# Gates of three transformer layers: repeated for their tokens by DMA instead of by one-hot products

## The chip, the cores and the metric

One core of one Trainium2 chip. The metric is device microseconds of one execution, the median of several runs. The kernel before takes 492.88 us (median of 3 runs, 492.77 to 495.61).

## The reference

Input x has 32 sequences of 32 tokens with 144 features (1,024 rows), and there is one condition vector of 144 features for each sequence. Four blocks follow one another: a transformer layer (L0), a second one with normalised queries and keys (L1), a rotation (L2), and a third transformer layer (L3). Here the three transformer layers are called layers 0, 1 and 2. Each layer computes

```
ada = silu(c) @ W_ada + b_ada                  # one row of 6 x 144 per sequence
shift1, scale1, gate1, shift2, scale2, gate2 = split(ada, 6)
h = layernorm(x) * (1 + scale1) + shift1
x = x + gate1 * attention(h)                   # 16 heads of 9 features
h = layernorm(x) * (1 + scale2) + shift2
x = x + gate2 * (gelu(h @ W1 + b1) @ W2 + b2)  # 576 hidden features
```

The two gates belong to a sequence, so the same row of 144 numbers multiplies all 32 tokens of it. The rotation block makes, from the same condition, one skew-symmetric 64 x 64 matrix A per sequence and its exponential, and an orthonormal basis of a 144 x 64 matrix (a QR decomposition), and rotates x within that basis. All is 32-bit floating point.

## The kernel before, in words

**Tiles.** x lies in SBUF as eight tiles of 128 rows (`x[P, T, D]`, T = 8), four sequences to a tile: sequence 4t + b stands in partitions 32b to 32b + 31 of tile t. The gates are needed in that same form: `gates[P, NB, T, 2, D]`, for each layer n and tile t two rows of 144 in every partition.

**Order.** There is no planner: each engine has one program written out by hand, in order, and engines wait for one another on counting semaphores. An instruction that waits holds all later ones of its engine. For each layer n the programs go through modulation, projections (`project_qkv`), an attention pipeline over the eight tiles in stages st, and the MLP (`fc1`, ten products, then `fc2`, eight). Layer 0's attention uses its own path ("heads"), in ATT0 = 14 stages.

**The pair chain.** The QR decomposition is a serial elimination on a 64-row matrix, two columns at a step (`chain(steps)`, 67 steps in all). In a step TensorE broadcasts two rows into PSUM (`bcast_rows`, L283), VectorE runs some ten small instructions on them (`two_rows`, L744 to L772, its last one L771) and releases TensorE's next step. The steps are laid between other work: three in each stage of layer 0's attention, one in the fc1 products i < 2 and i >= 5, one after each fc2 product.

**The matrix exponential.** In stage 2 of layer 0, `rotation_generators` makes the generators on TensorE (L356), ScalarE copies them out to `vsb` (L1324, semaphore v_sb), and SP stores them to a scratch tensor in DRAM in eight pieces (L244) and reads them back in another layout into `EG` (L248, semaphore ld_v). In stage 4 VectorE waits for ld_v (L1092), multiplies by a sign pattern (L1093), and the exponential's products (`expm`, L368) start from there.

**The gates.** `gates_by_sequence(n)` makes layer n's two gates as 32 rows of 288 on TensorE and ScalarE copies them to `gsb` in SBUF (L1169, semaphore gseq_sb): layer 0 in stage 2, layers 1 and 2 in stage 3. Then they are repeated for the tokens. For each layer and tile, `spread_gates(i)` (L337 to L347) multiplies `gsb` with a 32 x 128 slice of a matrix of zeros and ones, `spread_seq`, which puts row 4t + b into partitions 32b to 32b + 31 of a PSUM bank, and ScalarE's `gates_by_token` (L1310 to L1314) copies the bank into `gates`. There are 24 of these, each of which the trace records as two TensorE instructions:

```python
pe.matmul(ps[:, SPREAD_BANK[i], 0:2 * D], spread_seq[:, t * P:(t + 1) * P],
          gsb[:, i // T, :], start=True, stop=True).then_inc(gate_ps, 1)
```

Layer 0's eight stand together in stage 4 (L622 to L626). The sixteen of layers 1 and 2 stand in layer 0's `fc1`, one or two behind each of its ten products (L686 to L688). `gates` of layers 1 and 2 can't be written before stage 2, because the first half of the generators' weights (`rotw0`) lies in the same memory until then. VectorE reads the gates in `gate1` (L1061) and `gate2` (L1070).

**GpSimd.** It adds the gated results to x (`add_delta`, L1383), makes the reciprocal deviations (`ln_rstd`), and behind layer 0's attention clears `vexp` (L1454), the memory in which `gsb`, `spread_seq` and `vsb` lie; it waits for the last spread product for that (L1452).

**SP's queue.** All loads but three small ones are issued by SP, in program order: in front, the inputs; then, once the first gates are made (L234, L235), the third ada weights and layer 0's weights (L236 to L238); then the generators' bounce (L240 to L248); then layer 1's weights (L249 to L251).

Of the kernel before, what the change touches and what calls it, by code (L numbers as in the profile page):

```python
# [8 lines left out]
F32 = mybir.dt.float32  # L9
# [4 lines left out]
P = 128  # L14
# [40 lines left out]
def fused_blocks(nc, x_in, cond_t, ada_w, qkv_w, proj_w, fc1_w, fc2_w, qk_gb, rot_w, p_in, pt_in,  # L55
                 eye, head_mask, below, seq_mask, skew, pair_mask, out):
    with ExitStack() as ctx:
# [94 lines left out]
        spread_seq = vexp[:].rearrange("p a b c -> p (a b c)")[0:SEQ, 1024:1024 + T * P]  # L152
# [3 lines left out]
        z_rot, y_rot = probs, probsT  # L156
        v_dram = nc.dram_tensor("v_scratch", (R, SEQ, R), F32, kind="Internal").ap()
# [9 lines left out]
        gseq_ps, gseq_sb, gate_ps, gate_sb = sem("gseq_ps"), sem("gseq_sb"), sem("gate_ps"), sem("gate_sb")  # L167
# [35 lines left out]
        SPREAD_BANK = [5 + i % 2 if i < T else i % 2 for i in range(NB * T)]  # L203
# [13 lines left out]
        def _(sp):  # L217
# [9 lines left out]
            sp.dma_start(spread_seq, seq_mask).then_inc(ld_const, 16)  # L227
# [11 lines left out]

            for r in range(2):  # L240
                sp.wait_ge(v_sb, r + 1)
                for q in range(B):
                    i0 = (r * B + q) * 8
                    sp.dma_start(v_dram[i0:i0 + 8].rearrange("i b j -> b i j"),  # L244
                                 vsb[32 * q:32 * q + 32, r].rearrange("b (i j) -> b i j", i=8)).then_inc(st_v, 16)
            sp.wait_ge(st_v, 16 * 2 * B)
            for p in range(2):
                sp.dma_start(EG[R * p:R * p + R, 1], v_dram[:, p:SEQ:2, :]).then_inc(ld_v, 16)  # L248
            sp.dma_start(wq[0:KR, 1], qkv_w[1]).then_inc(ld_wq[1], 16)  # L249
# [16 lines left out]
        def _(pe):  # L266
# [70 lines left out]
            def spread_gates(i):  # L337

                pe.wait_ge(gseq_sb, i // T + 1)

                if i >= T + 2:
                    pe.wait_ge(gate_sb, i - 1)
                elif 2 <= i < T:
                    pe.wait_ge(gate_sb, i - 1)
                t = i % T
                pe.matmul(ps[:, SPREAD_BANK[i], 0:2 * D], spread_seq[:, t * P:(t + 1) * P],  # L346
                          gsb[:, i // T, :], start=True, stop=True).then_inc(gate_ps, 1)  # L347


# [31 lines left out]
            def expm(e, steps):  # L381
# [5 lines left out]
                elif e == 1:  # L387
                    pe.wait_ge(ex_act, 1)
                    pe.wait_ge(gate_sb, T)
# [21 lines left out]
            def ln_transpose(i, h):  # L411
# [4 lines left out]
                if i == 2:  # L416
                    pe.wait_ge(gate_sb, NB * T)
# [51 lines left out]
            for n in range(NB):  # L469
# [139 lines left out]
                def beside_heads(st):  # L609

                    if st == 2:
                        pe.wait_ge(ld_const, 16 * 5)
                        pe.wait_ge(qkv_sb, T)
                        gates_by_sequence(0)
                        modulation(1)
                        rotation_generators(0)
                        rotation_generators(1)
                    elif st == 3:
                        gates_by_sequence(1)
                        modulation(2)  # L620
                        gates_by_sequence(2)
                    elif st == 4:  # L622
                        pe.wait_ge(gseq_sb, NB)
                        pe.wait_ge(ada_sb, NB)
                        for i in range(T):
                            spread_gates(i)  # L626
# [44 lines left out]
                def fc1(h):  # L671
                    pe.wait_ge(mod_done, 4 * n + 2 + h + 1)
                    for m in range(MC):
# [12 lines left out]
                        if n == 0:  # L686
                            for j in range(2 * T * i // (2 * MC), 2 * T * (i + 1) // (2 * MC)):
                                spread_gates(T + j)  # L688
# [21 lines left out]
        def _(v):  # L710
# [205 lines left out]
            for n in range(NB):  # L916
# [134 lines left out]
                def gate1(t):  # L1051
                    v.wait_ge(pr_ps, T * n + t + 1)
                    if n == 0 and t == 0:
                        v.wait_ge(gate_sb, T)
                    if t >= 4:
                        v.wait_ge(x_mid, T * n + t - 3)
                    elif n:
                        v.wait_ge(x_end, T * n)
                    if n == 1 and t == 0:
                        v.wait_ge(gate_sb, T * NB)  # L1060
                    v.tensor_tensor(delta[:, t % 4, :], ps[:, O_BANK[n], 0:D], gates[:, n, t, 0, :],  # L1061
                                    ALU.mult).then_inc(gated1, 1)
# [19 lines left out]
                def beside_heads(st):  # L1082

                    if st == 2:
                        v.wait_ge(ld_const, 16 * 5)
# [74 lines left out]
        def _(a):  # L1160
# [41 lines left out]
            for n in range(NB):  # L1202
# [109 lines left out]
                def gates_by_token(i):  # L1312
                    a.wait_ge(gate_ps, i + 1)
                    a.copy(gates[:, i // T, i % T].rearrange("p g f -> p (g f)"),  # L1314
                           ps[:, SPREAD_BANK[i], 0:2 * D]).then_inc(gate_sb, 1)

                for st in range(0 if n else ATT0):
# [7 lines left out]
                    elif st == 3:  # L1325
                        gates_by_sequence(1)
                        gates_by_sequence(2)
                    elif st == 4:
                        for i in range(T):
                            gates_by_token(i)  # L1330
# [18 lines left out]
                for i in range(2 * MC):  # L1349
# [7 lines left out]
                    if n == 0:  # L1357
                        for j in range(2 * T * i // (2 * MC), 2 * T * (i + 1) // (2 * MC)):
                            gates_by_token(T + j)
# [3 lines left out]
        def _(g):  # L1363
# [27 lines left out]
            for n in range(NB):  # L1391
# [3 lines left out]
                if n == 0:  # L1395
# [17 lines left out]
                    g.wait_ge(ld_const, 16 * 5)  # L1413
# [35 lines left out]
                if n == 0:  # L1449

                    g.wait_ge(st_v, 16 * 2 * B)
                    g.wait_ge(gate_ps, T * NB)  # L1452
# [76 lines left out]
```

## Time and profile before

| | |
|---|---|
| median of 3 runs | 492.88 us |
| profiled execution | 493.31 us |
| its span, first to last instruction | 491.5 us |
| mean granted TensorE clock | 0.812 of 2.4 GHz |
| TensorE busy | 382.4 us (78%) |
| VectorE busy | 297.7 us (61%) |
| ScalarE busy | 130.1 us (26%) |
| GpSimd busy | 96.9 us (20%) |
| DMA traffic | 11.12 MB, 23 GB/s over the span |

No engine is busy all the time, and the shares are averages over stages with different limits: the time is set by a chain that goes back and forth between TensorE (55% of the chain that ended last) and VectorE (32%). The DMA engines are full in the first 25 us and nearly idle after 86 us, but for two short loads of weights. The granted clock of TensorE has two levels here, 1.00 (2.4 GHz) and 0.50 (1.2 GHz).

### The profile page before, as it was taken

The numbers are of one execution on the slowest core, as the hardware profiler recorded it, in microseconds if no ns is written. First come the engines' busy times: TensorE is split into PE (matmuls) and PEld (weight loads), VectorE is DVE, ScalarE is ACT, GpSimd is POOL, SyncE is SP. The second block draws the span as 40 slices with busy tenths as digits, with TensorE's granted clock in tenths as the row PEclk, the third lists the DMA queues.
The fourth block names the chain that finished last, engine by engine and source line by source line (L and its number), as shares of the span: only waits on it lengthen the run. The fifth ranks groups of instructions, "written<-read, shape, count | busy, mean of one in ns | idle before, by whom it ended". The sixth has DMA issues, their size and how long they took to land.

```text
span 491.5 us, 12296 instructions
## 1 busy us (share of the span) xinstructions
PE 382.4 (78%) x5105; PEld 260.0 (53%) x5105; DVE 297.7 (61%) x1144; ACT 130.1 (26%) x246; POOL 96.9 (20%) x173
## 2 busy tenths in 40 slices
PE   3677889877779686579978756876899577987796
PEld 3543537577769675434466423553357443555346
DVE  6746715789985865764688578866521545475501
ACT  1011110222012220313400157842212016663130
POOL 7420001101141101010062182013011204052103
PEclk9998755558555875979995795999999576899899
DMA  8900057000000000000001100000000000000001
GB/s 182 209 13 0 6 146 149 1 3 6 3 4 5 3 3 3 3 1 0 0 3 53 44 0 0 3 2 1 1 0 3 0 0 1 1 3 1 2 0 48
DMA packets 9479, 11.12 MB, mean 23 GB/s; under 512 B 5272, under 2 KB 7968, under 8 KB 9104
## 3 DMA queue, kind: packets, MB, share of 16 engines
q1 hardware_dynamic: 8220, 9.67, 8.7%
q10 hardware_dynamic: 1204, 0.66, 0.7%
q8 instruction: 40, 0.66, 0.6%
q14 instruction: 15, 0.12, 0.1%
HBM read 9.22 MB, written 1.11 MB: 21 GB/s over the span
## 4 chain that ended last, share of the span: by engine, by line
PE 55%; DVE 32%; issue 6%; ACT 4%; POOL 2%; POOLq 0%; DVEq 0%; ACTq 0%
PE ps L270 12%; PE ps L271 10%; PE ps L368 6%; PE ps L283 5%; PE ps L698 4%; PE ps L346 3%; PE ps L567 3%; PE ps L431 2%; DVE fcol L768 2%; DVE xn L893 2%; DVE xmT L914 1%; DVE xmT L913 1%; DVE Pm L756 1%; PE ps L356 1%; DVE piv L752 1%
## 5 line engine op out<-in xcount | busy, mean ns | idle before, releaser
L1383 POOL TENSOR_TENSOR x<-x,delta 128x144 f32<-128x144 f32 x48 | 25.6, 534 | 141.7 <-DVE delta L1061 80.0
L270 PE MATMUL ps<-xmT,w 128*128 128x512 f32 (+1 forms) x60 | 34.4, 656 | 11.5 <-DVE xmT L914 11.5
L283 PE MATMUL ps<-W,ident 64*64 64x66 f32 x128 | 19.6, 295 | 23.2 <-DVE W L771 22.8
L1407 POOL TENSOR_SCALAR kexp<-qkv,m 128x144 f32<-128x144 f32 x16 | 12.4, 786 | 113.4 <-DVE vexp L1036 105.2
L698 PE MATMUL ps<-w,hT 128*128 128x144 f32 (+1 forms) x240 | 34.7, 304 | 0.0
L1355 ACT ACTIVATE hT<-ps 128x512 f32<-128x512 f32 (+1 forms) x30 | 17.9, 596 | 61.0 <-PE ps L271 61.0
L270 PE MATMUL ps<-wq,xmT 128*128 128x432 f32 x48 | 28.7, 686 | 6.6 <-issue 2.9
L698 PEld LDWEIGHTS ps<-w,hT 128*128 128x128 f32 (+1 forms) x240 | 32.3, 201 | 2.2 <-issue 2.0
L1436 POOL COPY vexp<-qkv 32x144 f32<-32x144 f32 x64 | 24.0, 375 | 45.8 <-ACT qkv L1243 42.1
L271 PE MATMUL ps<-xmT,w 128*128 128x512 f32 (+1 forms) x60 | 32.4, 623 | 0.0
L283 PEld LDWEIGHTS ps<-W,ident 64*64 64x64 f32 x128 | 14.2, 189 | 34.1 <-DVE W L771 28.7
L283 PE MATMUL ps<-M,ident 64*64 64x64 f32 (+31 forms) x128 | 14.6, 235 | 16.4 <-DVE M L771 16.4
L271 PE MATMUL ps<-wq,xmT 128*128 128x432 f32 x48 | 26.4, 639 | 0.0
L1070 DVE TENSOR_TENSOR delta<-ps,gates 128x144 f32<-128x144 f32 x24 | 7.4, 306 | 31.4 <-PE ps L698 31.2
L1284 ACT ACTIVATE probs<-probs 128x512 f32<-128x512 f32 (+1 forms) x24 | 13.5, 561 | 48.0 <-DVE probs L1000 48.0
L283 PEld LDWEIGHTS ps<-M,ident 64*64 64x64 f32 x128 | 11.1, 149 | 28.3 <-DVE M L771 24.0
L996 DVE TENSOR_REDUCE rowmax<-ps 128x16 f32<-128x512 f32 (+1 forms) x24 | 14.1, 586 | 18.5 <-PE ps L567 18.5
L781 DVE TENSOR_SCALAR SG<-ps 64x1 f32<-64x1 f32 x32 | 4.8, 149 | 33.8 <-PE ps L283 33.6
L1243 ACT COPY qkv<-ps 128x432 f32<-128x432 f32 x16 | 8.1, 518 | 59.4 <-PE ps L271 59.4
L775 DVE RECIPROCAL RD<-ps 64x1 f32<-64x1 f32 x32 | 4.9, 154 | 29.7 <-PE ps L283 29.6
L567 PE MATMUL ps<-kexp,qT 72*32 72x256 f32 x256 | 20.9, 457 | 2.2 <-ACT qT L1262 1.4
L270 PEld LDWEIGHTS ps<-xmT,w 128*128 128x128 f32 (+1 forms) x60 | 9.3, 187 | 23.3 <-DVE xmT L914 12.0
(191 smaller groups left out, 856.0 us busy)
## 6 DMA issues: line engine op xcount, KB each, us to landing
w<-fc_w_dram SPq DMA_DIRECT2D x6, 360.0 KB, 6.0
hT<-ada_w_dram SPq DMA_DIRECT2D x3, 540.0 KB, 6.8
gates<-rot_w_dram SPq DMA_DIRECT2D x1, 1280.0 KB, 13.9
wq<-qkv_w_dram SPq DMA_DIRECT2D x3, 270.0 KB, 6.8
EF<-rot_w_dram SPq DMA_DIRECT2D x1, 640.0 KB, 16.4
EG<-rot_w_dram SPq DMA_DIRECT2D x1, 640.0 KB, 18.1
x<-x_in_dram ACTq DMA_DIRECT2D x1, 576.0 KB, 8.2
out_dram<-x SPq DMA_DIRECT2D x2, 288.0 KB, 2.4
```

The costliest lines, as they stand in the source:

```text
L270: pe.matmul(dst, lhs(0, k0), rhs(0, k0), start=True, stop=False)
L271: return pe.matmul(dst, lhs(1, k1), rhs(1, k1), start=False, stop=True)
L283: mm = pe.matmul(ps[0:R, 7, ROW2 * i:ROW2 * i + stop - k], ident[0:R, k + i:k + i + 1].to_broadcast([R, R]), src[:, k:stop], start=True, s ...
L346: pe.matmul(ps[:, SPREAD_BANK[i], 0:2 * D], spread_seq[:, t * P:(t + 1) * P], gsb[:, i // T, :], start=True, stop=True).then_inc(gate_ps, 1)
L368: mm = pe.matmul(ps[row, banks[m // 8], (m % 8) * R:(m % 8 + 1) * R], lhs(row, m), rhs(row, m), start=True, stop=True)
L567: mm = pe.matmul(ps[TOK * b:TOK * b + TOK, t % 2, c * 256:(c + 1) * 256], qT[0:C, c, t * P + b * TOK:t * P + (b + 1) * TOK], kexp[0:C, p % ...
L698: mm = pe.matmul(ps[:, FC2_BANK[t % 2], 0:D], hT[0:rows, m, t * P:(t + 1) * P], w2[0:rows, s, m, :], start=m == 0, stop=m == MC - 1)
L996: v.tensor_reduce(rowmax[:, t % 2, :], s, AX.X, ALU.max).then_inc(max_done, 1)
L1284: a.activation(p, p, ACT.Exp, scale=DH ** -0.5).then_inc(exp_done, 1)
L1355: a.activation(hT[0:rows, m, HTOK * h:HTOK * (h + 1)], ps[0:rows, 4 + i % 2, :], ACT.Gelu if n < 2 else ACT.Gelu_apprx_tanh).then_inc(gelu ...
L1383: g.tensor_tensor(x[:, t, :], x[:, t, :], delta[:, t % 4, :], ALU.add).then_inc(done, 1)
L1436: link(g.tensor_copy(dst, src))
```

## The change

The 32 x 128 products and the 24 copies are dropped, and with them the matrix `spread_seq`, its load, the PSUM banks of the spread and the semaphores gate_ps and gate_sb. Instead SP stores each layer's `gsb[:, n, :]` (32 rows of 1,152 bytes) to a DRAM scratch tensor and reads it back with four loads a layer, one for each 32-partition group b. In such a load the source has a stride of 0 over the 32 tokens, so each partition gets the eight rows of its sequences 4t + b, one behind the other.

The pair for layer 0 stands in SP's program in front of the generators' bounce. The stores and loads for layers 1 and 2 stand behind the bounce's read-back and in front of layer 1's weights. VectorE's `gate1` waits at each layer's first tile for the four loads of that layer. GpSimd's clearing of `vexp` waits for the three stores instead of the last spread product. TensorE's expm(1) waits for gseq_sb and ada_sb instead of gate_sb, since it uses PSUM banks 5 and 6.

```diff
@@ SP
-            sp.dma_start(spread_seq, seq_mask).then_inc(ld_const, 16)
...
+            def store_gates(n):
+                sp.wait_ge(gseq_sb, n + 1)
+                sp.dma_start(gate_dram[n], gsb[:, n, :]).then_inc(st_gates[n], 16)
+
+            def load_gates(n):
+
+                sp.wait_ge(st_gates[n], 16)
+                for b in range(B):
+                    rows = bass.AP(gate_dram.tensor, gate_dram.offset + (n * SEQ + b) * 2 * D,
+                                   [[0, TOK], [B * 2 * D, T], [1, 2 * D]])
+                    sp.dma_start(gates[TOK * b:TOK * b + TOK, n].rearrange("p t g f -> p t (g f)"),
+                                 rows).then_inc(ld_gates[n], 16)
+
+            store_gates(0)
+            load_gates(0)
             for r in range(2):
                 sp.wait_ge(v_sb, r + 1)
...
                 sp.dma_start(EG[R * p:R * p + R, 1], v_dram[:, p:SEQ:2, :]).then_inc(ld_v, 16)
+            for n in range(1, NB):
+                store_gates(n)
+            for n in range(1, NB):
+                load_gates(n)
             sp.dma_start(wq[0:KR, 1], qkv_w[1]).then_inc(ld_wq[1], 16)
@@ TensorE
-            def spread_gates(i):
-
-                pe.wait_ge(gseq_sb, i // T + 1)
-
-                if i >= T + 2:
-                    pe.wait_ge(gate_sb, i - 1)
-                elif 2 <= i < T:
-                    pe.wait_ge(gate_sb, i - 1)
-                t = i % T
-                pe.matmul(ps[:, SPREAD_BANK[i], 0:2 * D], spread_seq[:, t * P:(t + 1) * P],
-                          gsb[:, i // T, :], start=True, stop=True).then_inc(gate_ps, 1)
...
                 elif e == 1:
                     pe.wait_ge(ex_act, 1)
-                    pe.wait_ge(gate_sb, T)
+                    pe.wait_ge(gseq_sb, NB)
+                    pe.wait_ge(ada_sb, NB)
                     pair_products(EX1, mat(A2), mat(A), steps)
...
-                if i == 2:
-                    pe.wait_ge(gate_sb, NB * T)
...
-                    elif st == 4:
-                        pe.wait_ge(gseq_sb, NB)
-                        pe.wait_ge(ada_sb, NB)
-                        for i in range(T):
-                            spread_gates(i)
...
-                        if n == 0:
-                            for j in range(2 * T * i // (2 * MC), 2 * T * (i + 1) // (2 * MC)):
-                                spread_gates(T + j)
@@ VectorE
                 def gate1(t):
                     v.wait_ge(pr_ps, T * n + t + 1)
-                    if n == 0 and t == 0:
-                        v.wait_ge(gate_sb, T)
+                    if t == 0:
+                        v.wait_ge(ld_gates[n], 16 * B)
...
-                    if n == 1 and t == 0:
-                        v.wait_ge(gate_sb, T * NB)
@@ ScalarE
-                def gates_by_token(i):
-                    a.wait_ge(gate_ps, i + 1)
-                    a.copy(gates[:, i // T, i % T].rearrange("p g f -> p (g f)"),
-                           ps[:, SPREAD_BANK[i], 0:2 * D]).then_inc(gate_sb, 1)
...
@@ GpSimd
                     g.wait_ge(st_v, 16 * 2 * B)
-                    g.wait_ge(gate_ps, T * NB)
+                    for st in st_gates:
+                        g.wait_ge(st, 16)
                     g.wait_ge(rstd_ready, 4)
                     link(g.memset(vexp[:], 0.0))
```

## Rows read from the trace of the kernel before

**Rows 1.** Chain of waits of the whole span: its shares by line.

```profile
...
by line: PE ps L270 11.6%; PE ps L271 9.9%; PE ps L368 6.2%; issue 5.6%; PE ps L283 4.8%; PE ps L698 4.1%; PE ps L346 3.2%; PE ps L567 2.7%; PE ps L431 2.2%; DVE fcol L768 1.8%; DVE xn L893 1.7%; DVE xmT L914 1.5%; DVE xmT L913 1.4%; DVE Pm
...
```

**Rows 2.** Timeline, TensorE, layer 0 stage 4: start, duration, instruction, count, idle before and releaser.

```profile
...
90.12 2.28 PE L346 MATMUL ps<-vexp 32*128 32x288 f32 x4
...
98.85 0.70 PE L283 MATMUL ps<-W,ident 64*64 64x66 f32 x4
...
```

**Rows 3.** Chain of waits, first MLP: start us, duration us, what.

```profile
...
221.75 0.68 PE ps L346 x2
...
225.14 1.16 PE ps L346 x4
...
```

**Rows 4.** Timeline, VectorE, the same stage 4.

```profile
...
95.01 0.67 DVE L1036 STREAM_TRANSPOSE vexp<-kexp 128x320 f32<-128x320 f32 x1
99.59 0.16 DVE L775 RECIPROCAL RD<-ps 64x1 f32<-64x1 f32 x1 [3.91 <-PE ps L283]
...
101.17 1.23 DVE L1093 TENSOR_TENSOR EG<-EG,sgn 128x1024 f32<-128x1024 f32 x1
...
```

**Rows 5.** Timeline, TensorE, first MLP's first product.

```profile
...
218.25 0.42 PE L283 MATMUL ps<-M,ident 64*64 64x34 f32 x4
...
222.35 1.07 PE L431 MATMUL ps<-ident,xn 128*72 128x128 f32 x8
...
231.17 0.41 PE L283 MATMUL ps<-M,ident 64*64 64x32 f32 x4
...
246.75 0.41 PE L283 MATMUL ps<-M,ident 64*64 64x22 f32 x4
...
```

**Rows 6.** Timeline, VectorE, the same stretch.

```profile
...
220.99 1.15 DVE L893 TENSOR_SCALAR xn<-x,mv,rstd 128x144 f32<-128x144 f32 x4
...
233.55 0.24 DVE L771 SCALAR_TENSOR_TENSOR M<-Pm,fcol,M 64x30 f32<-64x30 f32 x1
...
```

**Rows 7.** Timeline, TensorE, first MLP's second product.

```profile
...
252.14 0.40 PE L283 MATMUL ps<-M,ident 64*64 64x18 f32 x4 [0.93 <-DVE M L771]
...
259.97 0.60 PE L283 MATMUL ps<-M,ident 64*64 64x12 f32 x4 [0.78 <-DVE M L771]
...
263.56 0.60 PE L283 MATMUL ps<-M,ident 64*64 64x10 f32 x4 [0.29 <-DVE M L771]
...
```

**Rows 8.** Timeline, SP's DMA issues, after the weights of layer 0.

```profile
...
61.12 0.90 SPq L238 DMA_DIRECT2D w<-fc_w_dram  x2
68.42 5.34 SPq L244 DMA_DIRECT2D v_scratch<-vexp  x8
75.13 1.28 SPq L248 DMA_DIRECT2D EG<-v_scratch  x2
...
```

**Rows 9.** Timeline, ScalarE: the gates' copies out of PSUM, layers 0 and 2.

```profile
...
60.23 0.39 ACT L1169 COPY vexp<-ps 32x288 f32<-32x288 f32 x1 [7.12 <-PE ps L271]
...
84.80 0.39 ACT L1169 COPY vexp<-ps 32x288 f32<-32x288 f32 x1 [5.65 <-PE ps L271]
...
```

**Rows 10.** DMA issues: out<-in, count, KB each, median us to landing.

```profile
...
w<-fc_w_dram SPq DMA_DIRECT2D x6, 360.0 KB, 6.0
...
v_scratch<-vexp SPq DMA_DIRECT2D x8, 64.0 KB, 1.8
EG<-v_scratch SPq DMA_DIRECT2D x2, 256.0 KB, 5.7
...
```

**Rows 11.** Windows: us; busy PE, PEld, DVE, ACT, POOL (instructions); clock; DMA share; GB/s.

```profile
...
60.00:64.00 4.00, 4.00 (x33) 3.88 (x32) 0.62 (x4) 0.39 (x1) 0.00 (x0) 0.50 0.66 155
254.00:258.00 4.00, 2.46 (x20) 2.19 (x21) 3.32 (x22) 0.00 (x0) 0.75 (x2) 1.00 0.00 0
...
340.00:364.00 24.00, 21.32 (x64) 8.57 (x65) 11.37 (x58) 5.54 (x10) 1.26 (x2) 1.00 0.00 0
...
```

**Rows 12.** Timeline, TensorE: two pauses marked issue.

```profile
...
116.81 0.23 PE L513 MATMUL ps<-kexp,qkv 32*32 32x16 f32 x1 [2.10 <-issue]
...
272.32 1.78 PE L270 MATMUL ps<-wq,xmT 128*128 128x432 f32 x2 [2.85 <-issue]
...
```

More of the change, by code:

```diff
@@ L55, in fused_blocks @@
 def fused_blocks(nc, x_in, cond_t, ada_w, qkv_w, proj_w, fc1_w, fc2_w, qk_gb, rot_w, p_in, pt_in,
-                 eye, head_mask, below, seq_mask, skew, pair_mask, out):
+                 eye, head_mask, below, skew, pair_mask, out):
     with ExitStack() as ctx:
@@ L156, in fused_blocks @@
         z_rot, y_rot = probs, probsT
+        gate_dram = nc.dram_tensor("gate_scratch", (NB, SEQ, 2 * D), F32, kind="Internal").ap()
         v_dram = nc.dram_tensor("v_scratch", (R, SEQ, R), F32, kind="Internal").ap()
@@ L166, in fused_blocks @@
         silu_done, ones_set, ada_ps, ada_sb = sem("silu_done"), sem("ones_set"), sem("ada_ps"), sem("ada_sb")
-        gseq_ps, gseq_sb, gate_ps, gate_sb = sem("gseq_ps"), sem("gseq_sb"), sem("gate_ps"), sem("gate_sb")
+        gseq_ps, gseq_sb, st_gates = sem("gseq_ps"), sem("gseq_sb"), [sem(f"st_gates{n}") for n in range(NB)]
+        ld_gates = [sem(f"ld_gates{n}") for n in range(NB)]
         v_ps, v_sb = sem("v_ps"), sem("v_sb")
@@ L202, in fused_blocks @@
         QKV_BANK = [[4 + t % 3 if t < QKV_FIRST[n] else 7 for t in range(T)] for n in range(NB)]
-        SPREAD_BANK = [5 + i % 2 if i < T else i % 2 for i in range(NB * T)]
         O_BANK = (2, 3, 3)
@@ L611, in beside_heads @@
                     if st == 2:
-                        pe.wait_ge(ld_const, 16 * 5)
+                        pe.wait_ge(ld_const, 16 * 4)
                         pe.wait_ge(qkv_sb, T)
@@ L1084, in beside_heads @@
                     if st == 2:
-                        v.wait_ge(ld_const, 16 * 5)
+                        v.wait_ge(ld_const, 16 * 4)
                         v.tensor_scalar(kscale[:], kmask[:], gb[:, 2:3], None, ALU.mult)
@@ L1327, in _ @@
                         gates_by_sequence(2)
-                    elif st == 4:
-                        for i in range(T):
-                            gates_by_token(i)
                     for e in EXPM_AT.get(st, ()):
@@ L1356, in _ @@
                                  ACT.Gelu if n < 2 else ACT.Gelu_apprx_tanh).then_inc(gelu_done, 1)
-                    if n == 0:
-                        for j in range(2 * T * i // (2 * MC), 2 * T * (i + 1) // (2 * MC)):
-                            gates_by_token(T + j)
         @block.gpsimd
@@ L1412, in _ @@
                     g.memset(vb[:], 0.0)
-                    g.wait_ge(ld_const, 16 * 5)
+                    g.wait_ge(ld_const, 16 * 4)
                     for i in range(2):
@@ L1514 @@
         "below": -(np.arange(R)[:, None] > np.arange(R)[None]).astype(f),
-        "seq_mask": np.repeat(np.eye(SEQ, dtype=f), TOK, axis=1),
         "skew": (np.concatenate([ij, ij]) * scale).astype(f),
```

1 line of the change is left out of this document (removed).

## The prediction

> **What bounds the kernel now.** I read the chain of waits first, for the share of the line that goes. The one-hot products stand in it with 3.2% [rows 1], 15.7 us of 491.5. They sit in two places: eight for layer 0 between 90.12 and 98.85 [rows 2], and sixteen for layers 1 and 2 spread over the first MLP, where the chain has six pieces of 1.16 us and four of 0.68 us, 9.7 us in sum (one of each kind in [rows 3]). ScalarE's copies overlap TensorE and don't hold the chain. Whoever stops here forecasts 15.7 us less. So I read both places in the timelines of TensorE and VectorE and asked what is late next. In both, TensorE shares the time with another serial thing, the pair chain of the 64-column elimination: L283 on TensorE, about a dozen small VectorE instructions, L283 again. When the spread goes, that round trip stands behind it.
>
> **Layer 0's eight products.** TensorE does them between two chain steps. VectorE is done with the earlier step, and with the split of values behind it, at 95.01 + 0.67 = 95.68; then it sits 3.91 us until TensorE's step of 98.85 reaches it at 99.59 [rows 2, 4]. Without the products TensorE issues that step before VectorE is free, so VectorE goes on at 95.68, and everything behind (the skew product of 101.17, exponential step 0) comes 3.91 us earlier, not the 8.73 us from 90.12 to 98.85. Late next is VectorE's own queue. Taken: **3.9 us**; ends 0 (if something else holds the step) and 8.7.
>
> **The sixteen in the first MLP.** Up to its second half's transpose 3 us of products go, but that transpose, issued at 222.35, needs VectorE's normalisation, which ends at 220.99 + 1.15 = 222.14 behind a chain step of its own [rows 5, 6]. It gains 0.2 us; the rest turns into waiting for VectorE. Between it and the chain step of 231.17 stand two more groups of 1.16 us [rows 3, 5], where TensorE waits for nothing else: 2.3 us. From 231.17 to 246.75 there are five intervals with a chain step each, 15.58 us [rows 5]. The round trip of a step is 2.62 us to VectorE's end at 233.55 + 0.24, and some 0.06 back: 2.68 us [rows 5, 6]. TensorE's own work in an interval without the spread, two products of 0.95 us and a step of 0.34, is 2.24 us and fits inside. Check: in the MLP's second product, where no spread stands, three intervals from 252.14 to 259.97 take 2.61 each [rows 7]. So 5 x 2.67 = 13.35 us, 2.2 us less. Place sum: 0.2 + 2.3 + 2.2 = **4.7 us**; ends 0.2 and 9.7.
>
> **ScalarE and GpSimd.** The 24 gate copies are worth nothing by themselves: they filled gaps in which ScalarE waited for TensorE. GpSimd's clearing of the value buffer waited for the last spread; it now waits for three stores and for its own rstd_ready, so it runs in front of the MLP instead of behind it. Behind it stand the residual adds of the second product, needed only by the fifth gate multiply, which the chain paces. Worth 0, and if that cover were gone at most the length of one add.
>
> **What is added.** Three stores of 37 KB and twelve loads, each 32 rows x 8 x 1,152 bytes = 295 KB, 1.18 MB a layer. SP's part for layer 0 is put ahead of the rotation's stores. SP ends its weight issues at 61.12 + 0.90 = 62.02 [rows 8]; the gates are in SBUF since 60.23 + 0.39 [rows 9], so the store issues at once. Its data are behind 1.4 MB of weights: it lands between 64.3 (1.8 us, as the other stores) and about 68 (the weights' 6.0 us from 61.6, and a little) [rows 8, 10]. I take 68.5, and four issues of 0.46 to 0.64 us give 70.8. The rotation's eight stores, issued from 68.42 to 73.76, now go from 70.8 to 74.6. Their data queue behind 1.18 MB of gates. Nearest rates: the weights, 1.4 MB from 60.3 to 67.6, 190 GB/s; and the read-back of the rotation, 512 KB in 256-byte pieces in about 6.8 us, 77 GB/s [rows 8, 10]. That is 6.2 or 15.3 us from 68.9; pieces of 1,152 bytes are nearer to the weights' rows, I take 7. The stores land at 77 (slow end 86), two read-back issues (1.28) and 5.7 us make 84 (slow end 93). The read-back is wanted at 101.17 - 3.91 = 97.26 [rows 4]. Cost **0** at both ends, with a cover of 4 to 13 us; if it is gone, every us later is a us of the end, since VectorE waits in order with the elimination and the attention queued behind L1092. Layer 0's first gate multiply comes two stages after that, and its loads land before the read-back: 0. Layers 1 and 2: their last gates are ready at 84.80 + 0.39 [rows 9], and eight loads (2.36 MB) and the next layer's weights behind them end by 130 even at 77 GB/s; those weights are first used at 272 [rows 12], the gates later still: 0. SP's fifteen issues at about 0.5 us hold nobody else. The dropped 128 KB mask load ends no wait: 0.
>
> **The clock.** In the second product the granted clock is still 1.00 from 254 to 258, though TensorE works 2.46 of 4 us, and then falls; an interval grows from 2.61 to 3.59 us (259.97 to 263.56) [rows 7, 11]. My sum takes the old pattern, shifted. The Trainium skill (TensorE: Matmul & The Clock Gate, section on why this matters for kernels) ties the lower level to idle gaps between bursts, which would leave rival B no place; the trace agrees in part only, since 60 to 64 is fully busy at 0.50 [rows 11].
>
> **Sum.** 3.9 + 4.7 = 8.6 us off the profiled execution's 493.31 is 484.7. That execution lies 0.4 above the median of 492.88, so against the median 484.3. A measurement of this kernel can't tell 1% (4.9 us) from no change: faster is below 488.0, slower above 497.8.
>
> **Rivals.**
> A. *All of it comes back*, since the chain is weaker than I read: 492.9 - 15.7 = 477.2. For it, the chain of waits; against, VectorE's 3.91 us of idle and the round trip. Chance 0.07.
> B. *The clock falls earlier.* TensorE, less busy in the MLP, loses 1.00 before the second product: six intervals at 0.8 to 1.0 us more give back 5 to 6 us, 489.7. For it, the fall at 260 after thin work; against, the second layer's first MLP product stays at 1.00 with 2.7 us of idle in 24 [rows 11]. Chance 0.13.
> C. *Slower: the gates' loads hold up the rotation's bounce*, at VectorE's wait for the read-back (L1092). The point: the stores behind the loads must land by 90, so the loads must be done by about 88.4, 60 GB/s; at 42 GB/s the gain is gone; below 35 GB/s the kernel is slower by over 1%. At 30 GB/s (39 us, 20 late) it takes 504. For it, all 32 partitions of a load read the same eight rows of DRAM, which no row of the trace shows; against, the slowest transfer seen makes 77 GB/s with far smaller pieces. Chance 0.06. The Trainium skill (DMA: Bandwidth & Descriptors, section on latency and other measured facts) reports 103 instead of 207 GB/s for copies whose rows lie at certain wide pitches; no run here shows such a halving, and by an estimate from it the loads would still be in time.
> D. *Instruction fetches wait behind the 2.36 MB* that now move while TensorE runs its many small products. Prices: stalls marked "issue" of 2.10 us, and of 2.85 us beside a load of weights [rows 12]. Two of them: 489. Chance 0.06.
> E. *The change does less than it says*: in one of the two places another wait ends with the removed one and nothing moves: 488 to 489. Chance 0.05.
>
> **Numbers.** The forecast, 480 to 488, has 0.63. The range 479 to 490 adds B, D and E, and leaves out A, C and a little of the others. Faster 0.78 (forecast, A, and parts of B, D and E), same 0.16, slower 0.06.
>
> **What would show it.** Right: no L346 records; VectorE's idle in front of the chain step after the split of values near 0, and the skew product at 97; in the first MLP chain intervals of 2.6 to 2.7 us with TensorE idle 0.4 before each, an idle of about 1.5 us before the second half's transpose, and the stage of 35 us near 30. Wrong: an idle of VectorE ended by the read-back, L270 and L271 at half speed between 216 and 240, or new "issue" idles between 85 and 115. The forecast fails most easily at the clock's pattern, which is copied and not derived.

## Result: half of the forecast gain, and where the rest went

The changed kernel takes 491.52 us, the kernel before beside it 494.65 us (medians of 20 executions each). The ratio is 0.9914, 95% interval 0.9886 to 0.9942: some 4.3 us less (2.9 to 5.6), where 8.6 were forecast. By the medians it is 3.1 us. A ratio leaves out executions in a slow state (over 1.5% above their kernel's fastest), while a median counts them all. A second timing of the same kernel gave 0.9952 (0.9911 to 0.9992). The profiled execution took 491.87 us, its span is 489.9 us at a mean granted clock of 0.794.

The page of its profile, busy time by engine and the chain of waits by engine and line:

```profile
PE 370.3 (76%) x5057; PEld 255.2 (52%) x5057; DVE 297.8 (61%) x1144; ACT 120.7 (25%) x222; POOL 96.9 (20%) x173
...
PE 53%; DVE 34%; issue 6%; ACT 4%; POOL 2%; DMA 0%; SPq 0%; POOLq 0%; DVEq 0%; ACTq 0%
PE ps L288 10%; PE ps L289 9%; PE ps L373 7%; PE ps L694 5%; PE ps L301 5%; PE ps L435 3%; PE ps L571 2%; DVE fcol L764 2%; DVE xn L889 2%; DVE Pm L752 2%; DVE piv L748 2%; DVE RD L782 2%; DVE xmT L910 2%; DVE xmT L909 1%; DVE W L767 1%
```

The spread's 3.2% of [rows 1] is gone from the chain, and with it the 24 products and the 24 copies. DMA and SP have no share; to see what came instead one has to go to the places. **Place one**, layer 0's chain steps (VectorE of the changed kernel, the same stretch as [rows 4]; start, duration, instruction, idle before):

```profile
94.34 0.67 DVE L1032 STREAM_TRANSPOSE vexp<-kexp 128x320 f32<-128x320 f32 x1
94.87 0.14 DVE L771 RECIPROCAL RD<-ps 64x1 f32<-64x1 f32 x1
...
96.58 1.23 DVE L1087 TENSOR_TENSOR EG<-EG,sgn 128x1024 f32<-128x1024 f32 x1
```

The idle of 3.91 us in front of the chain step is gone. The skew product stands at 96.58 where 97.26 was forecast; 0.67 us of that is a head start which this execution already had at the 20th chain step (92.46 against 93.13), so the place itself gives 3.92 us. **Place two**, the first MLP (TensorE, the stretch of [rows 5]):

```profile
216.84 0.42 PE L301 MATMUL ps<-M,ident 64*64 64x34 f32 x4 [0.37 <-DVE M L767]
...
220.79 1.07 PE L435 MATMUL ps<-ident,xn 128*72 128x128 f32 x8 [1.62 <-DVE xn L889]
...
227.28 0.41 PE L301 MATMUL ps<-M,ident 64*64 64x32 f32 x4
...
229.96 0.41 PE L301 MATMUL ps<-M,ident 64*64 64x30 f32 x4 [0.35 <-DVE M L767]
...
240.87 0.41 PE L301 MATMUL ps<-M,ident 64*64 64x22 f32 x4 [0.88 <-DVE M L767]
```

From the step with 34 columns to the one with 22 it was 246.75 - 218.25 = 28.50 us and is 240.87 - 216.84 = 24.03: 4.5 us less. **The transfers** (SP's issues; the list of DMA issues with KB each and median us to landing; SP's waits: us, times, longest):

```profile
61.39 0.43 SPq L241 DMA_DIRECT2D gate_scratch<-vexp  x1
67.36 1.80 SPq L249 DMA_DIRECT2D gates<-gate_scratch  x4
69.21 5.37 SPq L258 DMA_DIRECT2D v_scratch<-vexp  x8
77.15 1.28 SPq L262 DMA_DIRECT2D EG<-v_scratch  x2
...
84.91 4.39 SPq L249 DMA_DIRECT2D gates<-gate_scratch  x8
89.33 0.49 SPq L267 DMA_DIRECT2D wq<-qkv_w_dram  x1
...
90.39 0.98 SPq L269 DMA_DIRECT2D w<-fc_w_dram  x2
```

```profile
gates<-gate_scratch SPq DMA_DIRECT2D x12, 288.0 KB, 6.1
...
v_scratch<-vexp SPq DMA_DIRECT2D x8, 64.0 KB, 4.9
EG<-v_scratch SPq DMA_DIRECT2D x2, 256.0 KB, 4.5
```

```profile
SPq L249 <- DMA gate_scratch<-vexp: 5.5, 1, 5.5
```

The rotation's read-back is issued at 77.15, lands by about 83 and is wanted at 96.58. The bounce of the rotation holds nothing up.

**What was not in the sum** stands in TensorE's timeline behind place one:

```profile
96.61 0.70 PE L301 MATMUL ps<-W,ident 64*64 64x66 f32 x4 [3.12 <-DVE W L767]
...
100.44 1.96 PE L373 MATMUL ps<-EG 64*64 64x64 f32 x31
104.52 1.98 PE L373 MATMUL ps<-EG 64*64 64x64 f32 x32 [2.12 <-issue]
...
108.82 3.50 PE L373 MATMUL ps<-EG 64*64 64x64 f32 x64
```

In the middle of the exponential's 64 small products TensorE stops for 2.12 us, with no semaphore awaited. The next 64 take 3.50 us where they took 2.08 before. The windows (columns as in [rows 11]) tell what else goes on:

```profile
88.00:92.00 4.00, 1.52 (x72) 1.29 (x64) 3.86 (x13) 0.42 (x1) 0.00 (x0) 0.50 1.08 198
...
96.00:100.00 4.00, 2.53 (x133) 2.30 (x133) 3.71 (x15) 0.00 (x0) 0.73 (x1) 0.50 1.09 233
100.00:104.00 4.00, 2.40 (x36) 2.32 (x37) 3.79 (x15) 0.42 (x1) 0.00 (x0) 0.50 0.51 133
...
108.00:112.00 4.00, 4.00 (x112) 3.91 (x105) 2.84 (x4) 1.72 (x4) 0.00 (x0) 0.50 0.02 6
```

All 16 DMA engines are full until about 102: layers 1 and 2's gate loads (2.36 MB) and the next layer's weights (1.13 MB) were issued between 84.91 and 91.37. The clock is still 0.50 until 112.

### The profile page after: what moved, and what is told of

Read it like the earlier page. It is cut to its first block, busy times and chain, and to the rows that moved or that the text cites. A ratio compares the mean times of both kernels' runs of the same rounds, so it can differ in the third digit from the quotient of the medians.

```text
span 489.9 us, 12170 instructions
## 1 busy us (share of the span) xinstructions
PE 370.3 (76%) x5057; PEld 255.2 (52%) x5057; DVE 297.8 (61%) x1144; ACT 120.7 (25%) x222; POOL 96.9 (20%) x173
## 4 chain that ended last, share of the span: by engine, by line
PE 53%; DVE 34%; issue 6%; ACT 4%; POOL 2%; DMA 0%; SPq 0%; POOLq 0%; DVEq 0%; ACTq 0%
PE ps L288 10%; PE ps L289 9%; PE ps L373 7%; PE ps L694 5%; PE ps L301 5%; PE ps L435 3%; PE ps L571 2%; DVE fcol L764 2%; DVE xn L889 2%; DVE Pm L752 2%; DVE piv L748 2%; DVE RD L782 2%; DVE xmT L910 2%; DVE xmT L909 1%; DVE W L767 1%
## 5 line engine op out<-in xcount | busy, mean ns | idle before, releaser
L288 PE MATMUL ps<-xmT,w 128*128 128x512 f32 (+1 forms) x60 | 34.9, 666 | 11.5 <-DVE xmT L910 11.5
L694 PE MATMUL ps<-w,hT 128*128 128x144 f32 (+1 forms) x240 | 37.2, 318 | 0.0
L694 PEld LDWEIGHTS ps<-w,hT 128*128 128x128 f32 (+1 forms) x240 | 34.6, 213 | 1.9 <-issue 1.6
L289 PE MATMUL ps<-xmT,w 128*128 128x512 f32 (+1 forms) x60 | 33.3, 639 | 0.0
L288 PE MATMUL ps<-wq,xmT 128*128 128x432 f32 x48 | 27.5, 659 | 6.6 <-issue 2.8
L289 PE MATMUL ps<-wq,xmT 128*128 128x432 f32 x48 | 25.4, 614 | 0.0
L435 PE MATMUL ps<-ident,xn 128*72 128x128 f32 x80 | 15.5, 359 | 11.9 <-DVE xn L889 8.2
L373 PE MATMUL ps<-EG 64*64 64x64 f32 x384 | 20.7, 298 | 2.1 <-issue 2.1
```

The lines of the kernel that those rows point to most:

```text
L288: pe.matmul(dst, lhs(0, k0), rhs(0, k0), start=True, stop=False)
L289: return pe.matmul(dst, lhs(1, k1), rhs(1, k1), start=False, stop=True)
L373: mm = pe.matmul(ps[row, banks[m // 8], (m % 8) * R:(m % 8 + 1) * R], lhs(row, m), rhs(row, m), start=True, stop=True)
L435: mm = pe.transpose(dst, xn[:, t, c * C:(c + 1) * C], ident[:, :])
L694: mm = pe.matmul(ps[:, FC2_BANK[t % 2], 0:D], hT[0:rows, m, t * P:(t + 1) * P], w2[0:rows, s, m, :], start=m == 0, stop=m == MC - 1)
```

## The theories

*Backlog* (the word leaves open whether it is the depth of the queues or the full engines that count): TensorE's instructions come over the same DMA engines (the page's row of DMA queues is `q8 instruction: 40, 0.66, 0.6%`: 40 packets, 0.66 MB). Behind 3.5 MB of loads two of them come late; TensorE stalls in its many small products, and its clock rises later. *Rivals*: the removal itself is worth less than 8.4 us (the sum of the two places); the clock falls earlier in the thinner MLP; the stall depends on where the fetch blocks lie in TensorE's program; any traffic beside the products costs, not its backlog; the run-to-run scatter makes the gap. The expectations call the backlog theory F, the clock's pattern alone theory C, the place of the fetch blocks theory P. To compare them I read in every profile the time between two of VectorE's chain steps that frame the exponential's first part: the 20th and 25th updates `W<-Pm,fcol,W` (starts 93.13 and 115.28 in the kernel before, 22.15 us; 92.46 and 113.86 in the changed one, 21.40 us). It is called *the frame* below.

```
kernel           ratio   95% interval      frame us  issue stall(s) in the EG products and L534's
before             -                       22.15     none
changed          0.9914  0.9886 - 0.9942   21.40     2.12
changed, again   0.9952  0.9911 - 0.9992   21.72     2.12, 0.24
weights_first    0.9955  0.9921 - 0.9989   21.76     1.82, 0.24
double_loads     1.0050  1.0004 - 1.0096   28.08     3.45, 4.90
late_loads       0.9867  0.9822 - 0.9912   18.29     none
late_gates       0.9779  0.9686 - 0.9873   18.27     none
late_gates_2     0.9890  0.9856 - 0.9924   18.28     none
spaced_loads     0.9867  0.9826 - 0.9909   18.27     none
one_late         0.9887  0.9842 - 0.9931   18.77     none
no_repeat        0.9876  0.9829 - 0.9923   18.30     none
layer0_only      0.9926  0.9892 - 0.9960   18.29     none
layers12_only    0.9921  0.9887 - 0.9955   22.19     none
before, again    0.9964  0.9921 - 1.0007   22.18     none
```

The last line, the unchanged kernel against itself, tells what a ratio is worth here: about 0.4% either way. The frame repeats within 0.1 us where there is no stall (18.27 to 18.30 but for one_late, and 22.15 to 22.19 with the eight products in place), and differs by 0.3 us between the two profiles of the changed kernel. It carries the argument.

The last column is for one place only. Pauses marked issue stand elsewhere too, with the DMA engines nearly idle: the kernel before has the 2.10 us of [rows 12] at 116.81 (DMA share 0.02 from 114 to 118), no_repeat has 1.14 at 113.07. Spaced_loads has 1.17 at 110.76 and 1.61 at 114.59. So a pause with that mark is no proof of a backlog. But all of them from 60 to 220 us, some sixty in the fourteen profiles, end 2.2 to 3.1 us after the start of one of TensorE's fetch packets. That is what shows that they are waits for instructions.

## Experiments: is it the loads, and is it the removal?

**late_loads**: the eight loads and layer 1's weights wait until ScalarE is through with the exponential (issued from 203.64).

```diff
+            sp.wait_ge(ex_act, 3 + SQUARINGS)
             for n in range(1, NB):
                 load_gates(n)
             sp.dma_start(wq[0:KR, 1], qkv_w[1])
```

> The changed kernel, but the eight loads for layers 1 and 2 and layer 1's weights behind them are held back until the matrix exponential is done (about 205 us). Theory F (traffic delays TensorE's instruction fetch at 85 to 103 us, which costs a stall of 2.1 us in the exponential's products and a clock rise that comes later): the stall at 102 goes, the chain's last W step is at 137 instead of 139.9, and the time falls 3 us below the changed kernel, ratio to before about 0.985. Theory C (the gain is given back by the clock's pattern alone): as the changed kernel, 0.991, and the stall may stay. Theory P (the stall depends on where the fetch blocks of TensorE's program lie, not on traffic): the stall stays, 0.991.

Median 487.95 against 493.43, the frame 18.29. TensorE's timeline and windows:

```profile
101.99 3.67 PE L374 MATMUL ps<-EG 64*64 64x64 f32 x63
...
107.47 2.08 PE L374 MATMUL ps<-EG 64*64 64x64 f32 x64
```

```profile
100.00:104.00 4.00, 3.14 (x95) 3.03 (x89) 3.83 (x18) 0.42 (x1) 0.00 (x0) 0.50 0.01 4
104.00:108.00 4.00, 4.00 (x181) 3.85 (x179) 3.76 (x17) 2.29 (x3) 0.84 (x2) 0.66 0.02 4
```

No stall, though TensorE's program is the same to the instruction, so the place of the fetch blocks (theory P) does not make it. The clock has risen before the second round of products, which is back at 2.08 us. 22.15 - 18.29 = 3.86 us is what place one yields, 3.9 was forecast; the changed kernel keeps 0.4 to 0.75 of it.

**no_repeat**: no spread, no stores, no loads; the gate multiplies read one constant vector.

```diff
-            store_gates(0)
-            load_gates(0)
...
-                    if t == 0:
-                        v.wait_ge(ld_gates[n], 16 * B)
...
-gates[:, n, t, 0, :],
+gates[:, 0, 0, 0, :],
...
+            v.memset(gates[:, 0, 0, 0, :], 0.5)
```

> Leaves out the repetition altogether: no one-hot products, no copies, no stores and loads of gates; every gate multiply reads one constant row set to 0.5. What the removal alone is worth. The forecast's sum (8.6 us, ends with the kernel) gives 0.982; theory F gives the same, 0.982, since no traffic is added; theory C gives 0.991, as the changed kernel: removing TensorE work does not pay 8.6 us whatever the transfers do; theory P 0.991 with the stall near 102 us in place.

Median 487.46, the frame 18.30; from the step with 34 columns to the one with 8 it takes 44.83 us, as the changed kernel does. So the late loads cost nothing that can be measured. The removal alone is worth 6.1 us by the ratio (3.8 to 8.4 by its interval), not the 8.6 that both the forecast and theory F gave it (ratio 0.982 expected, 0.9876 measured).

**layer0_only** and **layers12_only**: one half of the change each.

Both start from the kernel before. Layer0_only drops the eight products of stage 4, layers12_only the sixteen in the MLP; what each adds on SP (the core of its diff):

```diff
+            sp.wait_ge(gseq_sb, 1)
+            sp.dma_start(gate_dram[0], gsb[:, 0, :]).then_inc(st_gate0, 16)
...
+                sp.dma_start(gates[TOK * b:TOK * b + TOK, 0].rearrange("p t g f -> p t (g f)"),
+                             rows).then_inc(ld_gate0, 16)
```

```diff
+            for n in range(1, NB):
+                sp.wait_ge(gseq_sb, n + 1)
+                sp.dma_start(gate_dram[n], gsb[:, n, :]).then_inc(st_gates[n], 16)
...
+                    sp.dma_start(gates[TOK * b:TOK * b + TOK, n].rearrange("p t g f -> p t (g f)"),
+                                 rows).then_inc(ld_gates[n], 16)
```

> Only layer 0's gates by DMA; the sixteen products of layers 1 and 2 stay in the first MLP. Additive forecast: 3.9 us, 0.992. Theory F: 0.992 too, since the eight loads of layers 1 and 2 are absent from 85 to 103 us. Theory C and theory P: the 3.9 us are mostly gone by 120 us, 0.998 to 1.0.

> Only the gates of layers 1 and 2 by DMA; layer 0's eight products stay in stage 4. Additive forecast: 4.7 us, 0.990. Theory F: TensorE's dense products start 4.6 us later than in the changed kernel, behind the end of the traffic, so little or no stall, 0.990 to 0.992. Theory C: about half is given back in layer 1, 0.995. The chain's M steps through the first MLP gain 4.7 us in all theories.

Medians 489.92 and 490.48 against 493.43. The ratios give 0.74% and 0.79%, together 1.5% where the whole change has 0.5 to 0.9%; with intervals of 0.3 to 0.4% on each, that alone would be little. The frame is clearer. Layer0_only gains its full 3.86 us there and layers12_only nothing (22.19, the old frame), but the two together keep 0.4 to 0.75 of it. Layers12_only has the same 3.5 MB at the same time. TensorE's timeline:

```profile
90.99 6.09 PE L359 MATMUL ps<-vexp 32*128 32x288 f32 x12 [0.43 <-ACT gates L1322]
...
103.19 3.67 PE L381 MATMUL ps<-EG 64*64 64x64 f32 x63
```

Its eight products, few and long, run until 97.08, and the small products come only at 103.19, when the traffic is over (the last data packet starts at 102.05). Up to there TensorE's program is that of the kernel before, so the fetches can be compared. Counted from the 20th chain step, the first (92.15) starts 4.9 us later than in the kernel before, behind the loads, and nothing waits for it. The second (100.88) starts within 0.2 us of its old place, 2.3 us ahead of the small products: the eight long products put off the place where it is due until the traffic is nearly over. The full change removes that delay and adds the traffic.

## Experiments: how much traffic, in what order?

**double_loads**: each layer's gates are loaded a second time after the first has landed, and the gate multiply waits for both: 5.9 MB from 84.22 on.

```diff
+            for n in range(1, NB):
+                sp.wait_ge(ld_gates[n], 16 * B)
+                load_gates(n)
...
-                        v.wait_ge(ld_gates[n], 16 * B)
+                        v.wait_ge(ld_gates[n], 16 * B * (2 if n else 1))
```

> The changed kernel with the eight loads of layers 1 and 2 made twice, the second set as soon as the first has landed; layer 1's weights come behind both. The traffic between 85 and 103 us of the changed kernel reaches to about 115 us. Theory F (traffic delays instruction fetch): the fetches near 106 and 110 us come late too, further stalls marked issue of 1 to 3 us each between 102 and 118 us, the W steps at 130 us are 2 to 5 us later than in the changed kernel, the time 493 to 496. Theory C (only the clock's pattern matters): as the changed kernel, 491.5.

Median 498.41 against 493.71. The ratio of 1.005 is only just clear of 1. Both the time (493 to 496 expected) and the stalls (1 to 3 us each) are larger than theory F had said. The frame is 28.08. TensorE's timeline:

```profile
105.19 1.97 PE L376 MATMUL ps<-EG 64*64 64x64 f32 x32 [3.45 <-issue]
...
113.78 0.72 PE L537 MATMUL ps<-probsT,vexp 32*32 32x16 f32 x36 [4.90 <-issue]
114.43 3.68 PE L376 MATMUL ps<-EG 64*64 64x64 f32 x64
```

Two stalls of 8.35 us in sum and one more round of products at the low clock: 9.8 us over the frame without a stall, for twice the gate bytes.

**late_gates** and **late_gates_2** (one kernel, timed twice): layer 1's weights at once, the eight gate loads behind the exponential.

```diff
-            for n in range(1, NB):
-                load_gates(n)
             sp.dma_start(wq[0:KR, 1], qkv_w[1])
...
+            sp.wait_ge(ex_act, 3 + SQUARINGS)
+            for n in range(1, NB):
+                load_gates(n)
```

> The changed kernel with only the eight gate loads held back until the exponential is done; layer 1's weights (1.13 MB) are loaded at once behind the stores, from 85 to about 91 us. Theory F: the fetch near 88 us may be a little late but the one near 98 us is not, no stall at 102 us, time as the kernel with all held back, 488, ratio 0.987. If already 1.13 MB at this place are enough for the stall, 490 to 491.

> The kernel with the weights at once and the eight gate loads held back until the exponential is done, unaltered, for more times and a second profile: 488, ratio to before 0.984 to 0.990, the stretch 18.3 us. Its first profile with 481.6 us was a lucky one by its clock: this one 484 to 489.

Medians 488.26 and 488.62 against 493.71 and 494.1, frames 18.27 and 18.28: the 1.13 MB of weights alone, issued from 82.6 on, cost nothing (in the kernel before they are issued from 76.45 on and over by 85.3). The ratio of the first, 0.9779, rests on the three fastest of its six executions and has the widest interval; its median and the second timing put it with late_loads.

**weights_first**: the order turned round, all of it at once.

```diff
-            for n in range(1, NB):
-                load_gates(n)
             sp.dma_start(wq[0:KR, 1], qkv_w[1])
...
+            for n in range(1, NB):
+                load_gates(n)
```

> The changed kernel with layer 1's weights issued in front of the eight loads of layers 1 and 2, all at once: the same 3.5 MB in one backlog from 85 to about 103 us, in another order. Theory F (instruction fetch behind the backlog): as the changed kernel, the stretch between the W steps of about 92 and 114 us takes 21.4 us with a stall near 102 us, time 491 to 492.5. If the pattern of the repeated reads were the cause and not the backlog, the stall would come later, near 106 us.

TensorE's timeline of it:

```profile
102.10 1.97 PE L373 MATMUL ps<-EG 64*64 64x64 f32 x32 [1.82 <-issue]
```

Median 492.25, frame 21.76: the order is worth nothing that can be measured.

**one_late**: weights and layer 1's loads at once, layer 2's held: 2.3 MB, the last data packet starts at 97.62.

```diff
-            for n in range(1, NB):
-                load_gates(n)
+            load_gates(1)
...
+            sp.wait_ge(ex_act, 3 + SQUARINGS)
+            load_gates(2)
```

> The changed kernel with the four loads of layer 2 held back until the exponential is done, those of layer 1 and the weights at once: 2.3 MB behind the stores instead of 3.5, ended near 97 us. Backlog so far against the stretch: 1.1 MB 18.3 us, 3.5 MB 21.4 and 21.7, 5.9 MB 28.1. Theory F: the backlog is gone before the fetch that is due at 98 us, so 18.3 to 19 us, time 488 to 489. If the loss grew in proportion to the bytes, 19.9 us.

Median 488.54, frame 18.77. No stall, but the clock rose at 109.3, 8.8 us after the products' start, where late_loads, late_gates_2 and no_repeat have 4.5 to 4.7 us. The second round took 3.37 us of TensorE; all but 0.5 us of that stayed beside VectorE's work. So a late rise comes without a stall as well.

**spaced_loads**: all bytes, but each gate load is issued when the one before has landed.

```diff
                                  rows).then_inc(ld_gates[n], 16)
+                    if spaced:
+                        sp.wait_ge(ld_gates[n], 16 * (b + 1))
```

> As the kernel with the weights in front, but each of the eight loads is issued only when the one before it has landed: the same bytes at the same place, with at most one load of 295 KB waiting in the rings. If the fetch waits behind a backlog, each fetch is late by at most 1.5 us, the stretch takes 18.3 to 19.5 us and the time is that of the held-back kernels, 488. If it is the mere presence of traffic (DMA engines or memory ports shared), the stretch takes 21 us or more and the time is 491.5.

Median 488.42 against 494.1, frame 18.27. The windows show the DMA engines in use beside the products all the same, though less:

```profile
100.00:104.00 4.00, 3.54 (x63) 3.54 (x65) 3.79 (x15) 0.42 (x1) 0.00 (x0) 0.50 0.41 90
104.00:108.00 4.00, 4.00 (x200) 3.85 (x199) 3.79 (x15) 3.18 (x5) 1.59 (x2) 0.82 0.31 84
```

So traffic beside the products is not enough for the stall. But issuing the loads one by one changes two things: what stands queued, and how full the engines are (a share of 0.3 to 0.4 and 84 to 90 GB/s here, 1.07 to 1.09 and some 200 GB/s in the changed kernel). No run separates the two. Three kernels timed beside weights_first (492.25), spaced_loads, one_late and late_gates_2 (488.42, 488.54, 488.62), lie 3.6 to 3.8 us below it; the frame says 3.0 to 3.5. The starts of TensorE's fetch packets, read from the records of its instruction queue, fit:

```
kernel           fetches, us             first long run of EG products
late_loads       89.8    99.9   103.6    101.99
spaced_loads     91.4    98.8   102.2    100.91
one_late         93.1    98.3   101.8    100.54
changed          92.9   102.0   105.7    100.44
weights_first    90.0    99.4   103.2     98.32
double_loads     92.0   102.1   111.2     99.78
```

Where nothing stalls, the second fetch starts 2.1 to 2.2 us ahead of the products; in the changed kernel, weights_first and double_loads it starts 1.6, 1.1 and 2.3 us behind them, and the stall ends 2.5 to 3.1 us after it. In double_loads the third is late too, and the second stall ends at 113.78, 2.6 us behind 111.2. The first fetch is late wherever the engines are full: counted from the 20th chain step, it starts 4.6 us later in the changed kernel and 2.7 us later in spaced_loads than in late_loads. No stall follows at that place.

**after_again** and **before_again**: both kernels unchanged, for the scatter.

> The changed kernel once more, unaltered, for a second profile and times on this chip. Theory F: the stall near 102 us stands in this profile too, with the W step at 114 us some 3 us later than in the kernels without that traffic. If it is absent here, the stall of the first profile was chance.

> The kernel before once more, unaltered, for a second profile. If the clock's fall at 260 us of its first profile was a lucky late one, it falls here between 245 and 255 us as in all kernels measured since, and layer 1's start is some 1 us later; if it falls at 260 again, the earlier fall belongs to the thinner MLP of the changed kernels.

TensorE's timeline of after_again:

```profile
103.63 1.97 PE L373 MATMUL ps<-EG 64*64 64x64 f32 x32 [2.12 <-issue]
```

The stall comes back to the hundredth in another execution; it is no accident of one profile. The profile of before_again is of the longest of its eight executions (498.87 us, the median is 493.5). Its frame is that of the first profile. But its clock, which fell at 260 in the first, falls at 252.4, inside the 245 to 255 that its expectation named for the case that the first had been a lucky late one:

```profile
252.00:256.00 4.00, 4.00 (x20) 3.65 (x21) 2.90 (x19) 0.00 (x0) 1.26 (x3) 0.55 0.02 6
```

The seven steps from the one with 22 columns take it 21.24 us, and 20.04 in the first profile. One long execution is a hint, not a proof.

## Why the prediction was wrong

It said 484.3, from 479 to 490; the median is 491.52. A part of that distance is the base: the kernel before stood at 494.65 beside it and not at 492.88. But the ratio forecast was 484.3 / 492.88 = 0.983 and the measured one is 0.9914, inside the 1% that was called no change. The two places gave what was forecast; what failed is the 0 for the transfers of layers 1 and 2, and in part the clock's copied pattern.

- **The eight products, 3.9 us**: right, 3.86 in layer0_only, late_loads and no_repeat.
- **The sixteen, 4.7 us**: right to 0.2. In front of the transpose 222.35 - 218.25 = 4.10 became 3.95 (0.15; 0.2 forecast), from there to the step with 32 columns 8.82 became 6.49 (2.3; 2.3), and the five intervals 15.58 became 13.59 (2.0; 2.2): an interval is 2.72, not 2.67. TensorE's idle of 0.35 to 0.45 before the steps and of 1.62 before the transpose are the ones that were named (0.4, 1.5).
- **Layer 0's store, loads and the rotation's bounce, 0**: right. The store landed at 67.3 (68.5 taken), the read-back was issued at 77.15 (77). Loads whose 32 partitions read the same rows ran at some 200 GB/s (198 and 206 in the windows from 88 to 96); rival C is out.
- **"Layers 1 and 2: ... 0"**: this step failed. It asked only when the loaded data are used, 130 against 272, and found cover. It left out who else uses the DMA engines meanwhile: TensorE, for its instructions. It costs 3.1 to 3.5 us (21.40, 21.72 and 21.76 against 18.29), of which 1.8 to 2.1 are the stall itself and the rest goes with a round of products at the low clock. With it, the sum is 8.4 - 3.3 = 5.1 us, inside the interval of 2.9 to 5.6. Without it, in late_loads and no_repeat, the medians of 487.95 and 487.46 lie inside the forecast's 480 to 488.
- **Rival D** had that mechanism, its sign (new issue idles between 85 and 115) is in the trace, and its price was near (2 stalls of 2.1 to 2.9 us; measured one of 2.12 plus the late clock). That the price was near is in part luck: it was taken from the 2.10 us at 116.81, which stand there with the DMA engines idle. Its chance of 0.06 was too low. What spoke for it was in the rows: the loads issue right ahead of hundreds of small instructions of TensorE, and the very same step removes the eight long products that kept those instructions behind the traffic. The prediction had both and didn't connect them.
- **The clock, copied**: it missed as feared, with the cause open. At the low clock a step's interval is 3.23 us (248.75 to 251.98), 0.6 more and not rival B's 0.8 to 1.0. In the second product it fell at 248 in the changed kernel, where [rows 11] have 1.00 until 258; seven steps from the one with 22 columns take 20.80 us instead of 20.04. In late_gates_2 it fell at 238 and the stretch from the 21st to the 29th update of M takes 25.43 us instead of 23.24. That looks like rival B. But layer0_only keeps all sixteen products in its MLP, and there it falls at 248 as well (its windows):

```profile
244.00:248.00 4.00, 2.39 (x19) 1.93 (x19) 3.42 (x22) 0.00 (x0) 3.69 (x6) 1.00 0.00 0
248.00:252.00 4.00, 4.00 (x20) 3.65 (x21) 2.85 (x19) 0.00 (x0) 1.63 (x4) 0.54 0.02 6
```

  So the thinner first product isn't needed for it, and before_again, with all 24 products, points the same way: the pattern that was copied looks like a lucky one. Later on, in layer 1, the clock falls in both profiles of the changed kernel, where the kernel before holds 1.00. The stretch from the 29th to the 31st update of M takes 80.99 us in the first profile, 77.96 in the second and 77.43 in the kernel before. The window in the first:

```profile
330.00:334.00 4.00, 3.11 (x14) 2.66 (x14) 0.74 (x3) 1.65 (x2) 0.49 (x1) 0.57 0.00 0
```

And in the second, where it falls only behind 334:

```profile
330.00:334.00 4.00, 1.75 (x14) 1.56 (x14) 2.07 (x6) 1.65 (x2) 0.97 (x2) 1.00 0.00 0
334.00:338.00 4.00, 2.58 (x5) 0.79 (x6) 2.56 (x10) 0.00 (x0) 1.20 (x2) 0.84 0.00 0
```

  The Trainium skill (TensorE: Matmul & The Clock Gate, section on a second failure mode) tells of a clock that swings where the engine idles briefly and often between groups of products; the trace agrees for the second product, where TensorE idles 0.8 to 0.9 us in front of each step, one step in each 2.6 us, from 240.87 until the clock falls, and not longer at a time.

**What stays open.** The removal alone gives 6.1 us by the ratio (6.0 by the medians), the frame and the MLP 8.4. The difference has the size of these earlier falls (0.6 to 2.2 us in the second product, up to 3.6 in layer 1), but with one or two profiles of each kernel, whether the removal makes them likelier or they are scatter isn't settled. Nor is at which point a fetch is held, in its queue's turn on a DMA engine or in the memory behind it, or whether it is the depth of the queues or the full engines that hold it. The Trainium skill (Runtime: NRT & Kernel Launch, section on instruction fetch mechanics) says that an engine fetches its instructions in blocks of 16 KiB over a DMA queue of its own, at a cost that is mostly hidden. The trace agrees with the block (0.66 MB in 40 packets). It agrees with the hidden cost only in part: in the frame the fetches are hidden unless the loads stand beside them, but the kernel before waits 2.10 us at 116.81 with the DMA engines idle.

The better version is the change with the later loads: late_loads, late_gates_2 and spaced_loads stand at 0.987 to 0.989 of the kernel before. Late_gates is 4.65 us below the changed kernel timed beside it (488.26, 492.91); late_gates_2 and spaced_loads are 3.6 and 3.8 us below weights_first.

## What to carry to other kernels

A transfer whose data are wanted much later isn't free for that: ask also what else goes over the DMA engines in the meantime, the instructions of an engine with hundreds of small operations above all. Issue bulk loads behind such a stretch, or one at a time; here holding them back was worth some 3.6 us. And when a change takes away long, few instructions and adds traffic in the same place, cost the two together: each half was harmless alone in the frame.

## What the hardware did that I had not expected

- A stall marked issue of 2.12 us, the same to the hundredth in two executions, made by loads whose data TensorE never waits for; with 1.13 or 2.3 MB none, with 3.5 MB 1.82 to 2.12 us, with 5.9 MB 3.45 and 4.90 us. The same 3.5 MB with one load under way at a time: none at that place.
- Every pause of TensorE marked issue from 60 to 220 us ends 2.2 to 3.1 us after the start of a fetch packet, also where there is hardly any other traffic (116.81 in the kernel before, fetch at 114.48).
- In the profiles with a stall of about 2 us the clock rose 11.6 to 12.8 us after the products' start, and 4.5 to 4.7 us after it in late_loads, late_gates_2 and no_repeat. Whether the stall does it isn't shown, since one_late has 8.8 us without one.
- A source row of 1,152 bytes read for 32 partitions at once is as quick as weights: 295 KB in 6.1 us with others under way, at some 200 GB/s in sum.
